# The graph block's second product: two fp16 passes over split weights, or one fp32 pass

## The diff under test

The second product reads the unsplit fp32 weights and fp32 turned differences, in one fp32 matmul for each pair, tile and strip. The rounding on ScalarE and the subtraction on GpSimd go, with their buffers and semaphores. The buffer of the turned differences becomes fp32; the copy out of PSUM that fills it still reads fp16.

```diff
-                      ("u", (2, PAIRS, COLS), F32), ("dt", (3, TILES, PAIRS * P), F16),
+                      ("u", (2, PAIRS, COLS), F32), ("dt", (3, TILES, PAIRS * P), F32),
...
-                      ("et", (2, TILES * HEADS, 32), F32), ("a_hi", (2, TILES * HEADS, 32), F16),
-                      ("a_lo", (2, TILES * HEADS, 32), F16), ("h", (COLS,), F32)]
+                      ("et", (2, TILES * HEADS, 32), F32), ("h", (COLS,), F32)]
...
-                        pool.wait_ge(weights_high, base + t)
-                        blocks = slice(0, tiles(t - 1) * HEADS)
-                        pool.tensor_tensor(G["a_lo"][:, 1 - par, blocks], G["et"][:, 1 - par, blocks], G["a_hi"][:, 1 - par, blocks],
-                                           ALU.subtract).then_inc(weights_low, 1)
...
-                def rounded(t, par):
-                    act.wait_ge(weights_turned_ready, base + t + 1)
-                    blocks = slice(0, tiles(t) * HEADS)
-                    act.activation(G["a_hi"][:, par, blocks], G["et"][:, par, blocks], ACT.Copy).then_inc(weights_high, 1)
...
-                    pe.wait_ge(weights_high, base + t + 1)
+                    pe.wait_ge(weights_turned_ready, base + t + 1)
...
-                    for n, a in enumerate(("a_hi", "a_lo")):
-                        if n:
-
-                            pe.wait_ge(weights_low, base + t + 1)
-                        for q in range(PAIRS):
...
-                                    ins = pe.matmul(weighed_ps[:, g, o0:o0 + 2 * ROWS],
-                                                    G["dt"][rows, t % 3, tile, P * q:P * (q + 1)],
-                                                    G[a][rows, par, blk:blk + 2, 0:ROWS],
-                                                    start=(n + q + tile == 0), stop=(n == 1), tile_position=(32 * g, 0),
-                                                    skip_group_check=True)
+                    for q in range(PAIRS):
+                        for tile in range(tiles(t)):
+                            for g in range(STRIPS):
+                                rows = slice(32 * g, 32 * g + ROWS)
+                                o0 = 2 * ROWS * (TILES * q + tile)
+                                blk = HEADS * tile + 2 * q
+                                ins = pe.matmul(weighed_ps[:, g, o0:o0 + 2 * ROWS],
+                                                G["dt"][rows, t % 3, tile, P * q:P * (q + 1)],
+                                                G["et"][rows, par, blk:blk + 2, 0:ROWS],
+                                                start=True, stop=True, tile_position=(32 * g, 0), skip_group_check=True)
...
-                        dve.wait_ge(weights_low, base + t - 2)
+                        dve.wait_ge(weighed, base + t - 2)
```

More of the change, by code:

```diff
@@ L284, in program @@
         sums_ready, reciprocals_ready, weights_ready, weights_turned_ready = (sem(n) for n in ("sums_ready", "reciprocals_ready", "weights_ready", "weights_turned_ready"))
-        weights_high, weights_low = sem("weights_high"), sem("weights_low")
         weighed, weighed_moved, convolved, convolved_moved, convolved_used = (sem(n) for n in ("weighed", "weighed_moved", "convolved", "convolved_moved", "convolved_used"))
@@ L497, in step @@
                         differences(t + 1, 1 - par, b)
-                    if 1 <= t <= ALL_STEPS:
-                        pool.wait_ge(weights_high, base + t)
-                        blocks = slice(0, tiles(t - 1) * HEADS)
-                        pool.tensor_tensor(G["a_lo"][:, 1 - par, blocks], G["et"][:, 1 - par, blocks], G["a_hi"][:, 1 - par, blocks],
-                                           ALU.subtract).then_inc(weights_low, 1)
                 differences(0, 0, None)
@@ L715, in step @@
                     if t == ALL_STEPS:
-                        rounded(t - 1, (t - 1) % 2)
                         act.activation(small[:, 15:16], eps[:], ACT.Sqrt)
@@ L719, in step @@
                         u_out(t - 2, t % 2, 0)
-                    if 1 <= t < ALL_STEPS:
-                        rounded(t - 1, (t - 1) % 2)
                     if 3 <= t <= ALL_STEPS + 2:
```

## What the kernel has to compute

```python
x16 = x.astype(jnp.float16).astype(jnp.float32)
qh = x16.reshape(B * N, k, nheads, headdim)              # k = 10, headdim = 64
scores = jnp.einsum('bihd,bjhd->bhij', qh, qh) / np.float32(np.sqrt(headdim))
attn = jax.nn.softmax(scores, axis=-1)                   # fp32 weights
out = jnp.einsum('bhij,bjhd->bihd', attn, qh).reshape(B * N, k, total)
fused = out @ W_lin.T + b_lin
```

## The kernel as it stood

| | before |
|---|---|
| median of 3 runs | 439.99 us (439.39 to 444.69) |
| the profiled execution, time | 441.58 us |
| its span, slowest core | 439.7 us |
| spans of the 8 cores | 432.5 to 439.7 us |
| TensorE matmul busy | 342.0 us (78%) |
| VectorE busy | 315.8 us (72%) |
| ScalarE busy | 272.2 us (62%) |
| GpSimd busy | 163.7 us (37%) |
| chain that ended last | PE 43%, ACT 23%, DVE 19%, issue 10% |

### One profiled run, no edit

The page is one execution under the profiler, slowest core; times in us unless marked ns, Lnnn a source line. Parts: engine busy times, 40 slices in busy tenths (PEclk is TensorE's granted clock), DMA queues, the critical chain, the costliest instruction groups (busy, mean ns, idle before and its releaser), DMA issues.

```text
span 439.7 us, 18013 instructions; the slowest of 8 cores (432.5 to 439.7 us)
## 1 busy us (share of the span) xinstructions
PE 342.0 (78%) x8011; PEld 194.9 (44%) x8011; DVE 315.8 (72%) x833; ACT 272.2 (62%) x498; POOL 163.7 (37%) x157
## 2 busy tenths in 40 slices
PE   0221059979798888898996887988988889998996
PEld 0121057735454544453594444544544433434443
DVE  5989988368889899998505545978987755746254
ACT  2137153327989999998313376999999972115242
POOL 2066050135656656652003444566656610102000
PEclk9999997989989999999999878999999989999999
DMA  6200133450000000000236994000000100005030
GB/s 125 97 1 3 23 79 51 94 172 4 4 4 4 4 3 4 3 6 1 43 58 169 317 301 175 4 4 4 3 4 3 29 2 1 0 0 192 1 97 6
DMA packets 15436, 23.10 MB, mean 53 GB/s; under 512 B 4128, under 2 KB 7680, under 8 KB 15360
## 3 DMA queue, kind: packets, MB, share of 16 engines
q1 hardware_dynamic: 13552, 20.60, 16.7%
q10 hardware_dynamic: 1808, 1.36, 1.5%
HBM read 19.78 MB, written 0.08 MB: 45 GB/s over the span
## 4 chain that ended last, share of the span: by engine, by line
PE 43%; ACT 23%; DVE 19%; issue 10%; DMA 2%; POOL 2%; SPq 0%; ACTq 0%; DVEq 0%; POOLq 0%
ACT work L694 9%; PE weighed_ps L882 5%; PE conv_ps L871 5%; PE conv_ps L972 4%; PE conv_ps L979 4%; PE scores_ps L919 3%; PE weighed_ps L1062 3%; ACT work L706 3%; ACT work L644 3%; ACT work L658 3%; PE turned_ps L931 3%; PE weighed_ps L956 3%; ACT scores_ps L651 2%; DVE w_qkv L1308 2%; PE turned_ps L1062 2%
## 5 line engine op out<-in xcount | busy, mean ns | idle before, releaser
L489 POOL TENSOR_TENSOR work<-work 128x480 f16<-128x480 f32 (+1 forms) x88 | 88.2, 1025 | 61.3 <-DVE work L1442 56.8
L694 ACT ACTIVATE work<-weighed_ps 64x480 f32<-64x480 f32 (+1 forms) x176 | 97.6, 555 | 9.8 <-PE weighed_ps L956 8.7
L503 POOL TENSOR_TENSOR work<-work 128x512 f16<-128x512 f32 (+1 forms) x44 | 50.7, 1153 | 98.1 <-ACT work L658 98.1
L972 PE MATMUL conv_ps<-work,w_nb 128*128 128x480 f32 (+1 forms) x88 | 47.8, 627 | 15.7 <-ACT work L706 15.6
L1503 DVE TENSOR_REDUCE mx<-scores_ps 128x16 f32<-128x480 f32 (+1 forms) x44 | 28.3, 644 | 41.9 <-PE scores_ps L919 41.6
L644 ACT ACTIVATE work<-turned_ps 128x1024 f16<-128x1024 f16 (+1 forms) x44 | 44.2, 1005 | 16.6 <-PE turned_ps L931 15.7
L979 PE MATMUL conv_ps<-work,w_nb 128*128 128x480 f32 (+1 forms) x88 | 47.3, 621 | 0.0
L919 PE MATMUL scores_ps<-work 64*32 64x30 f16 x2816 | 35.6, 175 | 11.3 <-issue 11.1
L919 PEld LDWEIGHTS scores_ps<-work 64*32 64x32 f16 x2816 | 24.9, 91 | 36.5 <-issue 32.2
L956 PEld LDWEIGHTS weighed_ps<-work 30*128 30x128 f16 x2752 | 26.0, 94 | 29.6 <-issue 29.6
L465 POOL TENSOR_SCALAR w_qkv<-work,kcol 128x896 bf16<-128x896 f32 (+2 forms) x8 | 19.7, 2476 | 40.1 <-DVE kcol L1296 22.5
(11 more groups left out here) (266 smaller groups left out, 574.8 us busy)
## 6 DMA issues: line engine op xcount, KB each, us to landing
w_qkv<-w_q SPq DMA_DIRECT2D x2, 2048.0 KB, 22.2
marks_area<-w_o SPq DMA_DIRECT2D x2, 2048.0 KB, 23.6
work<-key_scratch SPq DMA_DIRECT2D x4, 512.0 KB, 5.9
work<-feats SPq DMA_DIRECT2D x32, 64.0 KB, 2.5
w_up_area<-w_a SPq DMA_DIRECT2D x1, 2048.0 KB, 11.0
w_qkv<-w_a SPq DMA_DIRECT2D x1, 2048.0 KB, 10.4
w_qkv<-w_k SPq DMA_DIRECT2D x1, 1024.0 KB, 8.5
w_qkv<-w_v SPq DMA_DIRECT2D x1, 1024.0 KB, 15.3
```

The costliest lines, as they stand in the source:

```text
L489: ins = pool.tensor_tensor(over(G["d"][:, slot, g, 32 * first:], [[32, n // GROUP], [K, GROUP], [1, K]]), over(G["sorted_t"][:, b, g, cols ...
L503: pool.tensor_tensor(G["a_lo"][:, 1 - par, blocks], G["et"][:, 1 - par, blocks], G["a_hi"][:, 1 - par, blocks], ALU.subtract).then_inc(wei ...
L694: ins = act.activation(over(G["u"][rows, par, q, :], [[ROWS, STRIPS], [ROWS * STRIPS, tiles(t)], [1, ROWS]]), over(weighed_ps[rows, 0, c0: ...
L972: pe.matmul(to, w_nb[:, L, 0, :], G["u"][:, par, 0, 0:n * K], start=True, stop=False)
```

## Measured

The kernel now needs 6.1% more time.

| | before | after |
|---|---|---|
| median | 440.83 us (4 runs, 439.39 to 444.69) | 466.64 us (4 runs, 464.17 to 468.18) |
| ratio after / before | | 1.0609, 95% interval 1.0571 to 1.0647 |
| the profiled execution, span of its slowest core | 441.58, 439.7 us | 468.18, 466.4 us |
| spans of the 8 cores | 432.5 to 439.7 us | 458.9 to 466.4 us |
| granted clock, mean of the two dies' medians | 0.974 | 0.977 |

The kernel became 6.1% slower, some 26 us. Ratios leave out executions in which one die was granted a lower clock and ran longer (one of four each with the removal alone and with the product alone), so they differ a little from the ratio of the medians. The second product is L936 now (was L956), the copy of the turned differences L635 (was L644). First the page after: busy times, two rows of the chain of waits, and the groups of the product and of the copy.

A forecast was written before the change was run, and what follows sets the result against it. The prediction took the pace to pass from ScalarE to TensorE, with a step of 4.86 - 0.64 + 0.8 = about 5.0 us, or 4.7 with faster rounds. Over about 43 steps that gave -7 to +7 us around 440 us, range 426 to 458.

The forecast's parts named there:

- no change: Whole kernel: a time within 2% of before, chance 0.43, against 0.27 for faster and 0.30 for slower.
- ScalarE sets the pace, its 0.63 us rounding is on the path, GpSimd's subtraction isn't.: Graph-layer steps: ScalarE busy 19.49 of 20 us; without its rounding a step of 4.86 us would shrink to about 4.23.
- VectorE's limit: Graph-layer steps without the rounding: VectorE's load allows about 4.6 us a step in the first layer, less in the second.
- The copy of the turned differences costs the same in fp32.: Copy in the graph-layer steps: stays one ScalarE pass of the same 1024 elements, at the same cost.
- TensorE's idle 0.64 us is eaten and the pace passes to it.: Graph-layer step: 0.8 us of added product time exceeds TensorE's only idle time, 0.64 us, so TensorE replaces ScalarE as pacer.
- the sum's form: Graph-layer step: 4.86 - 0.64 + 0.8 = about 5.0 us.
- A round of four fp32 instructions takes 0.08 us, the product 1.5 us.: Second product: 16 rounds of 0.08 us are 1.3 us, plus a tail of about 0.2; 0.8 us more than now.
- The other row, 0.06 us a round in four row tiles: Profile row of fp32 in four row tiles with 64 weight columns; at its pace a step would take 4.7 us.
- Between -7 and +7 us around 440.: Whole kernel, over about 43 steps: the rounding saved is swapped for the TensorE time added.
- two cases: Graph-layer step: about 5.0 us with rounds of 0.08 us, or 4.7 with rounds of 0.06 us.
- The named way to the other side: Second product: without overlap of the tiles' fp32 loads, rounds well over 0.1 us, steps 5.4 us or more, kernel 463 us.

The follow-up runs named there:

- the removal alone: Kernel before with ScalarE's rounding and GpSimd's subtraction deleted, the second product still two fp16 passes (values not the reference's): 427.28 us, ratio 0.9753.
- the product alone: Kernel before with the second product and turned differences in fp32, ScalarE's rounding and GpSimd's subtraction kept and still waited for: 480.06 us, ratio 1.0936.

## Looking back

### Why the prediction was wrong

The measured time is 6.1% above before (466.64 against 440.83 us). The prediction was 440 us with 426 to 458, and 0.43 on no change.

**The main cause.** The fp32 product is bound by its weight loads. Each fp32 matmul is two instructions with a load of 128 columns each. A round, one instruction on each of the four row tiles, took 0.116 us as a mean, and 112 ns from start to start once it ran; the fp16 rounds of before took 0.033 us. The record of a single load grew from 92 to 187 ns. Sixteen rounds make 1.94 us of TensorE in place of 0.61, and TensorE, which had 0.64 us of idle time in a step of 4.86 us, became the one that sets the pace, at 5.50 us. Halving the weight columns brought a round to 0.063 us (58 ns from start to start), a load's record to 133 ns and the kernel to 431.2 us; halving the moving columns left 0.115 us and 465.2 us. Running one row tile instead of four left 0.115 us, and all 128 rows without tiles left 0.108 us.

The Trainium skill, TensorE: Matmul & The Clock Gate, section "LDWEIGHTS (loading the stationary operand)", gives a load as the number of weight columns over 1.2, in ns, whatever the number of rows: an estimate of 107 ns for 128 columns and 53 for 64. The runs agree, with loads that follow each other by 112 ns and 58 ns, and with 30 rows as slow as 128. The Trainium skill's section "Weight-path perf modes — Fast Weight Load (FWL) and DoubleRow", on the same page, has the fast load only for 128 weights that aren't fp32, which fits the 0.033 us of the fp16 rounds.

**Point by point.**

- *ScalarE sets the pace, its 0.63 us rounding is on the path, GpSimd's subtraction isn't.* Right for ScalarE: with the rounding and the subtraction removed and the fp16 product kept, the kernel took 427.3 us against 438.0 (ratio 0.975), with a step of 4.48 us in the first layer that VectorE set, where the prediction had put VectorE's limit at 4.6, and 4.58 us in the second, where it had put it lower. That run took out both, so GpSimd's part wasn't measured apart; in the trace before no instruction is shown to wait for the subtraction.
- *The copy of the turned differences costs the same in fp32.* Right: 1005 ns before and after.
- *TensorE's idle 0.64 us is eaten and the pace passes to it.* Right: its idle time in the stretch from 160 to 180 us is zero, and the sum's form, 4.86 - 0.64 + the added product time, gives 5.55 us with the 1.33 us measured, against 5.50.
- *A round of four fp32 instructions takes 0.08 us, the product 1.5 us.* This is the step that failed: the size of the added product time. The product took 2.01 us, 1.33 more than before and not 0.8. The 0.08 us came from four untiled fp32 instructions with 128 weight columns, but those are transposes against the identity matrix, and they don't stand for an ordinary fp32 product: after the first they followed each other by 62 ns, where the product's rounds with as many weight columns came every 112 ns. The other row, 0.06 us a round in four row tiles, was a plain product but with 64 weight columns; the run with 64 columns gave the same 0.063. That row, doubled for 128 columns, would have told it: 16 rounds of 0.12 us are 1.9 us, and the step 5.5 us. The Trainium skill, TensorE: Matmul & The Clock Gate, section "Terms", names a transpose mode of weight loads and matmuls that is four times faster for fp32; no run here had the same load with and without it.
- *Between -7 and +7 us around 440.* The sum's own value for 0.08 us was a step of 5.0 us, which is +6 us in 43 steps (0.14 each), near 447 and not 440. The point was put midway between two cases of which only one was argued.
- *The named way to the other side: 463 us if the loads of the four row tiles don't overlap.* Its time was nearly met, and its mechanism is wrong: the tiles' loads do overlap fully, since one tile takes as long as four. A single load is simply that long.

**A row that held the price.** The trace before has plain fp32 loads of 128 columns in the convolution, too:

```profile
182.59 0.30 PEld L979 LDWEIGHTS conv_ps<-work,w_nb 128*128 128x128 f32 x2
```

The two loads of one matmul take 0.30 us together and 0.19 us each, so the second starts 0.11 us after the first. The matmuls there stream 480 columns and hide this; the product's stream 60 and don't.

**The two halves together.** Against before, the removal alone is 0.975, the fp32 product alone 1.094, both 1.061. So the product costs about 9% and the removal gives some 3% back, although TensorE sets the pace once both are in. With the product alone ScalarE's rounding stands in a loop with it (product, half out, rounding, convolution out, first part of the next convolution, next product) of 5.79 us; without the 0.66 us of the rounding that loop is shorter than TensorE's own 5.50 us.

### What to carry to other kernels

This stream of small fp32 matmuls was paced by its weight loads, and the passes over 30 or 60 moving columns lay under them. So price both, the load and the passes, for each instruction, and for fp32 count two loads to a matmul. Take the price from a row of the same kind, plain product for plain product and with the same number of weight columns, since here the transposes (62 ns) and the narrower loads (58 ns) showed a lower one than the 112 ns of the product. When the engine that paces a step is relieved by giving work to another, add up the other's idle time in that step first: here 0.64 us stood against 1.33 us of new work.

### What the runs showed of the hardware

- Four row tiles ran their fp32 loads side by side at no cost: 64 instructions on four tiles took 2.01 us, 16 on one tile 1.99.
- The same 16 rounds without tiles held TensorE for 1.73 us in place of 1.94, and shortened the step by 0.35 us in all (5.15 against 5.50), at nearly the same record of a load (192 ns against 187).
- Plain fp32 loads of 128 columns followed each other by 112 ns with 30 rows and with 128, fp32 transposes with as many weight columns (64 rows, 64 moving columns) by 62 ns.
- With three of the four row tiles left idle, TensorE as busy as with all four (85% of the span) and the same step of 5.5 us, the granted clock of some stretches of 20 us was 0.74 and the dies' medians 0.960 and 0.957 (0.978 and 0.975 with all four). The kernel took 472.3 us, 1.5% more by the two ratios (1.077 and 1.061). Two executions show this, and what lowered the clock stays open.
